# The second half of the tokens transposed by DMA instead of TensorE, in the opening of an eight-core Strassen kernel

## The edit

The transposes of chunks 8 to 15 leave TensorE. SyncE issues two DMA transposes for each (128x1024 bf16 each, from the normalised chunk straight into `aop`), behind the loads of x on the same queue; VectorE multiplies the transposed blocks by `rms_w` in place. ScalarE evacuates nothing of these chunks. Chunks 4 to 7 are transposed behind steps 1 and 3 instead of 0 to 3; chunks 0 to 3 use four pairs of PSUM banks instead of two; the first half of step 0 and of step 4 waits for VectorE's evacuations alone. The lists of VectorE and ScalarE are written out anew.

```diff
+BY_DMA = 8
+TR_BEHIND = {1: (4,), 3: (5, 6, 7), 5: (8,), 6: (9,), 7: (10,), 8: (11,), 10: (12,), 11: (13,), 13: (14,), 14: (15,)}
+STATS_IN = {4: 9, 5: 10, 6: 11, 7: 12, 8: 13, 9: 14, 10: 15}
 def tr_bank(c):
-    return 4 + 2 * (c % 2)
+    return (4, 6, 0, 2)[c] if c < 4 else 4 + 2 * (c % 2)
...
         def xn_of(c):                                   # GpSimd
-            if c >= 3:
+            if c >= BY_DMA + 3:
+                e.wait_ge(xt_ld[c % 3].sem, xt_ld[c % 3].at(c - 3, 1))
+            elif c >= 3:
                 e.wait_ge(pe_tr.sem, pe_tr.at(c - 3))
...
+        def transpose_by_dma(c):                        # SyncE
+            e.wait_ge(pool_xn.sem, pool_xn.at(c))
+            i, half, t0 = c // 8, (c // 4) % 2, (c % 4) * 128
+            for kh in range(2):
+                dst = a_op(i, (A11, A12, S3, A22)[2 * half + kh]).rearrange("p (k t) -> p k t", k=8)
+                e.dma_start_transpose(out=dst[:, :, t0:t0 + 128], in_=xn0[c % 3][:, kh * 1024:(kh + 1) * 1024]
+                                      ).then_inc(xt_ld[c % 3].sem, xt_ld[c % 3].mark(c, kh))
         for c in range(NC):
             load_x(c)
+            if c >= 14:
+                transpose_by_dma(c - 6)
...
+        for c in range(10, NC):
+            transpose_by_dma(c)
...
         def transpose_x(c):                             # TensorE
-            if c >= 2:
-                wait_evac(e, c - 2)
+            if c >= 4:
+                wait_evac(e, c - 2 if c >= 6 else c - 4)
...
             for k in range(KD):                         # in step(h)
+                if h in (0, 4) and k % 8 == 0:
+                    for c in range(h, h + 4):
+                        if k == 0:
+                            e.wait_ge(dve_ev.sem, dve_ev.at(c))
+                        else:
+                            e.wait_ge(act_ev.sem, act_ev.at(c, KD - 1))
...
         for h in range(NS):
-            if h in (0, 4):
-                for c in range(4):
-                    wait_evac(e, h + c)
             step(h)
...
-            if 4 + h < NC:
-                transpose_x(4 + h)
+            for c in TR_BEHIND.get(h, ()):
+                if c < BY_DMA:
+                    transpose_x(c)
...
-        for h in range(NS):                             # ScalarE
-            if 5 + h < NC and h != 3:
-                scale_of(5 + h)
-            if 4 + h < NC:
-                evac_of(4 + h)
...
+        step_gates(1)
+        scale_of(5)
+        evac_of(4)
+        scale_of(6)
+        scale_of(7)
+        evac_of(5)
+        evac_of(6)
+        evac_of(7)
+        scale_of(8)
+        for h in range(4, NS):
+            if h in STATS_IN:
+                scale_of(STATS_IN[h])
+            if STEPS[h][2] == 1 and STEPS[h][0] in (GA, ZG, F):
+                step_gates(h)
...
+        def rms_of(c):                                  # VectorE
+            half, t0 = (c // 4) % 2, (c % 4) * 128
+            e.wait_ge(xt_ld[c % 3].sem, xt_ld[c % 3].at(c, 1))
+            for kh in range(2):
+                blk = a_op(1, (A11, A12, S3, A22)[2 * half + kh]).rearrange("p (k t) -> p k t", k=8)[:, :, t0:t0 + 128]
+                ins = e.tensor_tensor(blk, blk, rmsw[:, 8 * kh:8 * kh + 8].rearrange("p (k o) -> p k o", o=1
+                                      ).to_broadcast([128, 8, 128]), ALU.mult)
+            ins.then_inc(dve_ev.sem, dve_ev.mark(c))
...
+        for c in range(4):
+            stats_of(c)
         e.wait_ge(rms_ld.sem, rms_ld.at("all"))
-        evac_of(0)
-        stats_of(3)
-        evac_of(1)
-        evac_of(2)
-        evac_of(3)
+        for c in range(4):
+            evac_of(c)
         stats_of(4)
-        for h in range(NS):
-            if h == 3:
-                evac_of(7)
-            if 5 + h < NC:
-                stats_of(5 + h)
+        stats_of(5)
+        stats_of(6)
+        evac_of(4)
+        stats_of(7)
+        evac_of(5)
+        evac_of(6)
+        evac_of(7)
...
+        step_gate(2)
+        step_gate(3)
+        stats_of(8)
+        for h in range(4, NS):
+            if h in STATS_IN:
+                stats_of(STATS_IN[h])
+            if STEPS[h][0] in (GB, Z):
+                step_gate(h)
+            for c in TR_BEHIND.get(h, ()):
+                rms_of(c)
-            if h == 13:
+            if h == 14:
                 s_sums_12(1)
                 s_sums_34(1)
             if h == 15:
                 t_sums(5)
                 s_sums_12(0)
```

More of the change, by code:

```diff
@@ L217, in signal @@
         return signals[name]
+    xt_ld = [signal(f"xt_ld{b}", 16) for b in range(3)]
     rms_ld = signal("rms_ld", 16)
@@ L416, in wait_evac @@
         e.wait_ge(dve_ev.sem, dve_ev.at(c))
-        e.wait_ge(act_ev.sem, act_ev.at(c, KD - 1))
+        if c < BY_DMA:
+            e.wait_ge(act_ev.sem, act_ev.at(c, KD - 1))
     def tensor_program(e):
@@ L672, in gate_of @@
             elif i == 1:
-                e.wait_ge(pe_tr.sem, pe_tr.at(NC - 1))
+                for c in range(NC - 3, NC):
+                    e.wait_ge(xt_ld[c % 3].sem, xt_ld[c % 3].at(c, 1))
             e.activation(block_of(sg, i, q), bank[:], AF.Silu if p == GA else AF.Sigmoid
@@ L693, in scalar_program @@
         scale_of(2)
+        scale_of(3)
         evac_of(1)
-        scale_of(3)
         evac_of(2)
@@ L698, in scalar_program, with step_gates @@
         scale_of(4)
-        for h in range(NS):
-            if 5 + h < NC and h != 3:
-                scale_of(5 + h)
-            if 4 + h < NC:
-                evac_of(4 + h)
-            if h == 3:
[L706 to L711, removed]
+        def step_gates(h):
+            for k in (h - 1, h):
+                p, b, sc = STEPS[k]
+                e.wait_ge(pe_prod.sem, pe_prod.at("step", p, b, sc))
+                gate_of(0, p, 0, quarter(STEPS[k]), ps[step_bank(k)])
+        step_gates(1)
[12 more added lines that the diff above has]
+                step_gates(h)
         e.wait_ge(pe_aw.sem, pe_aw.at("all"))
@@ L820, in evac_of @@
                             ALU.mult).then_inc(dve_ev.sem, dve_ev.mark(c))
+        def rms_of(c):
+            half, t0 = (c // 4) % 2, (c % 4) * 128
+            e.wait_ge(xt_ld[c % 3].sem, xt_ld[c % 3].at(c, 1))
+            for kh in range(2):
[3 more added lines that the diff above has]
+            ins.then_inc(dve_ev.sem, dve_ev.mark(c))
         def s_sums_12(i):
@@ L891, in vector_program, with step_gate @@
         e.memset(junk[:], 0.0).then_inc(dve_init.sem, dve_init.mark("junk"))
-        stats_of(0)
-        stats_of(1)
-        stats_of(2)
+        for c in range(4):
+            stats_of(c)
         e.wait_ge(rms_ld.sem, rms_ld.at("all"))
-        evac_of(0)
-        stats_of(3)
-        evac_of(1)
-        evac_of(2)
-        evac_of(3)
-        stats_of(4)
-        for h in range(NS):
-            if h == 3:
-                evac_of(7)
-            if 5 + h < NC:
-                stats_of(5 + h)
-            p, b, sc = STEPS[h]
[L909 to L913, removed]
-            if h == 13:
+        for c in range(4):
+            evac_of(c)
+        stats_of(4)
+        stats_of(5)
[5 more added lines that the diff above has]
+        evac_of(7)
+        def step_gate(h):
+            p, b, sc = STEPS[h]
+            e.wait_ge(pe_prod.sem, pe_prod.at("step", p, b, sc))
+            gate_of(0, p, 0, quarter(STEPS[h]), ps[step_bank(h)])
+        step_gate(2)
[9 more added lines that the diff above has]
+            if h == 14:
                 s_sums_12(1)
```

## The program it belongs to

```python
x = x + attn(layernorm(x))
x = x + ffn(layernorm(x))

def attn(x):                      # x: T x D, both 2048
    xn = rmsnorm(x) * rms_w
    out_gate = silu(xn @ Wga.T) * (xn @ Wgb.T)
    f = sigmoid(xn @ Wf.T + Wf_b)
    z = (xn @ Wz.T) * sigmoid(xn @ Wzg.T)
    h = linear_scan(f, z)         # h_t = f_t * h_{t-1} + z_t
    return (out_gate * h) @ Wout.T + Wout_b + x

def ffn(h):                       # 32 experts of rank 16, top 2
    g = normalised softmax(h @ Wr) kept at its two largest
    return sum over experts of g * (h @ U) @ V * (0.9 + 0.2 * g @ aw)
```

## Where the time went without the edit

| | before |
|---|---|
| time, median of 3 (lowest to highest) | 1390.42 us (1388.88 to 1458.29) |
| the profiled execution: time, span of its slowest core | 1390.51 us, 1388.5 us |
| TensorE matmuls busy | 1343.8 us (97%) |
| VectorE, ScalarE, GpSimd busy | 812.3, 321.9, 71.1 us |
| TensorE busy in 20 to 40, 40 to 60, 60 to 80, 80 to 100, 100 to 120 us | 13.17, 12.95, 19.39, 17.73, 17.85 us |
| its granted clock there | 1.00, 0.96, 0.86, 0.91, 1.00 |
| VectorE busy there | 11.62, 14.10, 16.98, 15.81, 9.78 us |
| the core's DMA engines there, mean GB/s | 332, 338, 236, 107, 53 |

### Profiler output for the unedited kernel

One profiled execution on the slowest core, in us unless ns is written; L12 is line 12 of the kernel. 1 busy time (PEld: TensorE's weight loads), 2 busy tenths in 40 slices (PEclk: granted clock), 3 DMA queues, 4 the chain that ended last, 5 costly groups with the idle time before them and its releaser, 6 DMA issues.

```text
span 1388.5 us, 19386 instructions; the slowest of 8 cores (1384.4 to 1388.5 us)
## 1 busy us (share of the span) xinstructions
PE 1343.8 (97%) x6614; PEld 620.0 (45%) x6614; DVE 812.3 (59%) x1395; ACT 321.9 (23%) x635; POOL 71.1 (5%) x82
## 2 busy tenths in 40 slices
PE   2789999999999999999999999999999999999998
PEld 2344444444444444444444444444444444444444
DVE  5676775465547546554754655575556555555555
ACT  3562221212112121211212121121223222222221
POOL 3530000000000000000000000000000000000000
PEclk9999999999999999999999999999999999999999
DMA  9944575329264182461753231142269555555532
GB/s 285 335 110 76 103 108 82 61 41 137 37 91 84 39 121 46 81 87 31 106 81 58 46 76 31 31 92 42 77 201 302 160 175 144 152 137 156 156 110 92
DMA packets 68591, 152.05 MB, mean 110 GB/s; under 512 B 38896, under 2 KB 53392, under 8 KB 55184
## 3 DMA queue, kind: packets, MB, share of 16 engines
q0 software_dynamic: 6816, 56.79, 26.4%
q1 hardware_dynamic: 61056, 87.70, 20.9%
q10 hardware_dynamic: 624, 6.33, 1.4%
HBM read 174.43 MB, written 36.70 MB: 152 GB/s over the span
## 4 chain that ended last, share of the span: by engine, by line
PE 91%; DMA 4%; ACT 2%; DVE 1%; issue 1%; POOL 0%; SPq 0%; ACTq 0%; DVEq 0%; POOLq 0%
PE ps L451 65%; PE ps L625 14%; PE ps L543 4%; PE ps L576 4%; PE ps L441 3%; DMA aop<-x 2%; DMA aop<-wob 1%; DVE stats L804 1%; ACT aop L648 1%; DMA aop<-sg 1%; PE ps L570 0%; PE ps L426 0%; ACT L636 0%; ACT L674 0%; SPq L323 0%
## 5 line engine op out<-in xcount | busy, mean ns | idle before, releaser
L451 PE MATMUL ps<-aop,wset 128*128 128x512 bf16 x4200 | 906.7, 379 | 0.0
L451 PEld LDWEIGHTS ps<-aop,wset 128*128 128x128 bf16 x4200 | 411.0, 98 | 495.5
L625 PE MATMUL ps<-aop,wset 128*128 128x512 bf16 x896 | 203.8, 379 | 0.8 <-DMA aop<-wob 0.8
L625 PEld LDWEIGHTS ps<-aop,wset 128*128 128x128 bf16 x896 | 87.7, 98 | 106.4 <-issue 1.3
L719 ACT ACTIVATE cu<-ps 128x512 f32<-128x512 f32 x75 | 44.7, 596 | 354.2 <-PE ps L451 342.7
L674 ACT ACTIVATE sg<-ps 128x512 bf16<-128x512 f32 x128 | 74.3, 596 | 162.6 <-DVE ps L936 67.4
L930 DVE TENSOR_TENSOR cu<-ps,cu 128x512 f32<-128x512 f32 x75 | 51.8, 691 | 95.6 <-PE ps L451 89.7
L945 DVE TENSOR_TENSOR ps<-ps,cu 128x512 f32<-128x512 f32 x75 | 52.2, 696 | 77.9 <-PE ps L451 77.9
L936 DVE TENSOR_TENSOR ps<-ps,cu 128x512 f32<-128x512 f32 x75 | 52.5, 700 | 72.2 <-PE ps L451 71.6
L933 DVE TENSOR_TENSOR cu<-ps,cu 128x512 f32<-128x512 f32 x75 | 51.9, 692 | 69.2 <-PE ps L451 68.5
L441 PE MATMUL ps<-aop,wset 128*128 128x512 bf16 x320 | 78.2, 405 | 5.0 <-ACT aop L648 5.0
(11 more groups left out here) (110 smaller groups left out, 778.0 us busy)
## 6 DMA issues: line engine op xcount, KB each, us to landing
wset<-wp POOLq DMA_DIRECT2D x42, 1024.0 KB, 9.5
aop<-x SPq DMA_DIRECT2D x16, 1024.0 KB, 17.7
wob<-wo POOLq DMA_DIRECT2D x4, 2048.0 KB, 28.1
wset<-x SPq DMA_DIRECT2D x8, 1024.0 KB, 5.1
fh<-x SPq DMA_DIRECT2D x8, 1024.0 KB, 5.0
gs<-og SPq DMA_DIRECT2D x28, 256.0 KB, 7.2
wset<-gs SPq DMA_DIRECT2D x8, 896.0 KB, 6.4
aop<-wob ACTq DMA_DIRECT2D x3, 2048.0 KB, 17.9
```

The source lines that it names most:

```text
L451: ins = e.matmul(out, w_op(m, wop)[:, kk * 128:(kk + 1) * 128], a_op(i, op)[:, kk * H:(kk + 1) * H], start=(kk == 0 and name in ("P1", "P6 ...
L625: ins = e.matmul(ps[n][:], tokens, wo_sb[n][:, k * 512:(k + 1) * 512], start=False, stop=(k == KD - 1), skip_group_check=True)
```

## Expected

The opening up to the first Strassen product was taken as the bound: TensorE's 7, perhaps 9, and some 5 us gained, VectorE's 9 to 10 and about 10 us given back, netted to 5: 1390.4 - 5 = 1385 us, 1371 to 1396.

## Measured

Run time went up by 0.54%.

| | before | after |
|---|---|---|
| time, median | 1390.16 us | 1397.44 us (1395.89 to 1398.27) |
| ratio, with its 95% interval | | 1.0054 (1.0041 to 1.0068) |
| the profiled execution: time, span of its slowest core | 1390.51 us, 1388.5 us | 1398.27 us, 1396.2 us |
| start of step 4, of step 12, of the first Strassen product | 60.16, 104.68, 132.75 us | 56.07, 107.59, 140.88 us |
| VectorE busy in 60 to 80, 80 to 100, 100 to 120 us | 16.98, 15.81, 9.78 us | 10.43, 13.75, 15.40 us |

Medians are over all executions; the ratios leave out the few, of any kernel, in which one die ran at a lower clock and took longer (1458.29 us, once, before the change).

What follows compares the result with a forecast made beforehand.

Steps and rivals of the forecast that it cites:

- TensorE gives up 7 us of transposes and perhaps 9 us of waits: Between steps 4 and 12, the change takes eight transposes, 7 us, off TensorE and may take 9 us of waits and slow matmuls.
- 5 us ahead of step 4: In the opening, packing chunks 5 to 7 and starting step 0 without all evacuations brings step 4 some 5 us earlier.
- VectorE's added work, 9 to 10 us: On VectorE, two multiplies, about 2.4 us, replace each chunk's 1.22 us evacuation; eight chunks add 9 to 10 us.
- VectorE idles some 10 us for chunk 8: Chunk 8's multiply precedes chunk 11's statistics and gates of steps 6 and 7; VectorE may idle about 10 us, TensorE waiting too.
- A transpose takes 4.3 us, so chunk 8 is the only one that hurts: DMA transposes in the opening: a transpose took 4.3 us; a wait was counted only for chunk 8, behind chunk 14's load.
- The sum: Whole kernel: gains ahead of the first product less what VectorE gives back, netted to 5 us gained, 1385 us.
- Slower if each transpose waited a whole load's 17.7 us and GpSimd stood still twice, 1420 us: Slow case in the opening: load-long transposes and GpSimd waiting for its buffer cost some 30 us; chance 0.04 of over 2% slower.
- Everything after the first product unchanged: From the first Strassen product to the kernel's end, the prediction left all times unchanged.

## Looking back

### Why the prediction was wrong

The prediction was 1385 us (1371 to 1396), 5 us faster; the kernel took 1397.44 us, 7.3 us slower, and 1.4 us outside the range.

**The main cause.** SyncE's transposes of chunks 11, 12, 13 and 15 run beside 1 MB weight loads that GpSimd issues at about the same moments. The slower of each chunk's two lands 10.6 to 12.1 us after issue, against 3.1 to 4.2 us for the chunks that met no load: beside a load the transposes got about one packet of 256 bytes for each 8 KB packet of the load (76 against 75 in 4 us), and only went through when it was done. VectorE, which works in order, has the multiplies of these chunks ahead of statistics and gates, so the delay goes on to the next chunks and holds PSUM banks from TensorE.

With the same new order of the engines' lists and the transposes left on TensorE the kernel took 1379.36 us: the rest of the change wins 10.6 us, and the DMA transposes with their multiplies cost 18 us. With three weight loads all but taken away, and nothing else changed, it took 1389.53 us, so the meeting with them is 8 of the 18 us. Moving the multiplies behind all statistics, with a fourth load cut as well, brought 1383.16 us, so some 6 us more hang on VectorE's order; with the loads in place the same move was no gain (1436.0 us, and 1393.63 us with three of them cut). What the last 4 us are, no run separates: VectorE's added multiplies, GpSimd's slower normalising beside them and the transposes beside the last loads of x are all still in that kernel.

**TensorE gives up 7 us of transposes and perhaps 9 us of waits.** The transposes went, and steps 4 to 9 ran without a break. But with the new order alone, the transposes still in TensorE's list, steps 4 to 11 took 35.7 us in place of 44.5 us, and all waits after step 4 were gone as well. The 9 us were won by the order, not by moving transposes to the DMA, and the new order gave 10.6 us where 5 us ahead of step 4 had been reckoned: step 4 came 4.1 us earlier, and the rest lies behind it.

**VectorE's added work, 9 to 10 us.** Right: 2 x 1.24 us for a chunk in place of one evacuation of 1.22 us.

**VectorE idles some 10 us for chunk 8.** Right in place and size: 9.15 us, its transposes being issued behind a load of x.

**A transpose takes 4.3 us, so chunk 8 is the only one that hurts.** This step failed: the transposes of the other chunks were put at no wait. The 4.3 us were a median of the kernel's last stage, where most transposes ran with no load beside them; two of that stage that did run beside loads of 1 and 2 MB took 7.90 and 10.38 us, in the same trace of the kernel before, and the medians hid them. In the opening five more chunks after chunk 8 met a load (9, 11, 12, 13 and 15), and their transposes took up to 8.1 us beside x and up to 12.1 us beside weights. The issue of the weight loads was in the kernel's text, directly behind the normalising of chunks 11, 13 and 15, and the prediction did not set them beside the transposes in time. VectorE's idle time for transposes was 20.8 us, not 10. Meeting the three weight loads cost 8 us of the 12.4 us between the forecast and the measured time: without them the kernel took 1389.53 us, inside the range.

**The sum.** 5 us was not the sum of the prediction's own terms: 21.5 us won less 19 to 20 us given back leaves about 2 us.

**Slower if each transpose waited a whole load's 17.7 us and GpSimd stood still twice, 1420 us.** The waiting for a load was the mechanism, at 10.6 to 12.1 us and not for every chunk. GpSimd did stand still twice, 13.9 and 7.7 us, but for statistics that VectorE had behind its multiplies, not for its buffer. When the multiplies were put late, the meeting reached 1436.0 us.

**Everything after the first product unchanged.** Right: in the changed kernel the first product came 8.1 us later and the time was 7.3 us longer. In all eight profiled executions the slowest core's span minus the start of its first product lies between 1253.6 and 1256.4 us.

The granted clock of TensorE adds to the cost of the long wait. TensorE stood idle from 92.5 to 107.6 us; the granted clock was 0.97 of full speed in 92 to 96 us, 0.50 (1.2 of 2.4 GHz) from 96 to 112 us, and 0.90 in 112 to 116 us. The 96 matmuls behind the wait took 23.46 us; before the change 95 took 20.67 us, behind a wait of 2.15 us.

### What to carry to other kernels

When work moves from an engine to DMA, list every transfer of the stretch with its issue time, whichever queue issues it, and price the new transfers by one that runs beside the same traffic, not by a quiet stage. In a list that runs in order, put what waits for DMA behind what other engines wait for; but look at what the freed engines then issue earlier, because here moving the multiplies late, by itself, made the transfers meet harder (1436.0 us). And when a change bundles a new order with a new mechanism, time the order alone: here it was the gain.

### What the runs showed of the hardware

- 256 KB moved from SBUF to SBUF in pieces of 256 bytes on SyncE's queue landed in 3.1 to 4.2 us alone, in 6.6 to 12.1 us beside a 1 MB load on either queue, and in up to 31.5 us in the kernel with the multiplies moved behind all statistics; a load suffered too there, 26.5 us where 7.5 to 10.4 us were usual. Transposing or plain copying made no difference to the landing (median 8.1 and 8.4 us). The Trainium skill, "DMA: Bandwidth & Descriptors", section "Issuing engines are not separate DMA queues", says that transfers started by ScalarE, SyncE or GpSimd run on the same 16 DMA engines and interleave; these traces agree: 75 packets of a weight load (0.61 MB) to 76 of the transposes (0.02 MB) in the same 4 us, then 1054 packets of transposes in the one microsecond after the load.
- The issue itself blocked: SyncE spent 2.6 us issuing a chunk's two transposes with the queue free, 9.5 to 9.9 us beside a weight load that had been issued ahead of them, and up to 22.75 us. In the changed kernel the blocked issue ended 0.1 to 0.3 us before the load landed. Two plain copies beside a weight load took 1.3 to 4.7 us to issue.
- GpSimd's normalising of a chunk took 2.05 us beside everything else, up to 3.7 us beside one to three of VectorE's in-place multiplies and 4.6 to 5.2 us beside four, and stayed at 2.05 us in the run where VectorE multiplied out of PSUM instead. The Trainium skill, "SBUF — State Buffer", section "Who interferes with whom", says that a VectorE instruction with two SBUF inputs contends with a GpSimd instruction that reads SBUF, and one with at most one SBUF input, outside the modes that use both ports, does not; these traces agree.
